# A line of reciprocal deviations: turned on VectorE before it is written, and a key product whose operands have another order

## The diff under test

The columns of `rstd` are padded to 32, and VectorE turns it in blocks of 32x32, after the fourth of its maxima, into `rstd_t`. In each of the four groups of 32 partitions 13 rows then hold 32 consecutive positions of the 13 tiles, and SyncE writes them in four transfers in place of one, so that the line has the position in the tile running fastest. `ctx_t` comes in the same order from the host, and the key product runs over plain slices.

```diff
-        rstd = two("rstd", [P, NS])
+        rstd, rstd_t = two("rstd", [P, BLOCK]), sb("rstd_t", [P, BLOCK])
...
-                sp.wait_ge(combined, c.upto(COMBINED, K_RSTD))
-                sp.dma_start(rstd_line[p].rearrange("(p t) -> p t", t=KT), rstd[p][:, 0:KT]).then_inc(line_out[p], 16)
+                sp.wait_ge(rstd_turned, c.upto(1, 1))
+                line = rstd_line[p].rearrange("(t g j) -> g t j", t=KT, j=BLOCK)
+                for g in range(P // BLOCK):
+                    sp.dma_start(line[g], rstd_t[g * BLOCK:g * BLOCK + KT, :]).then_inc(line_out[p], 16)
...
-                sp.wait_ge(line_out[p], c.loads(16))
+                sp.wait_ge(line_out[p], c.loads(16 * (P // BLOCK)))
...
+                    pool.wait_ge(rstd_turned, c.shift(-2).upto(1, 1))
...
+            def turn_rstd(c):
+                dve.wait_ge(combined, c.upto(COMBINED, K_RSTD))
+                if not c.first(1):
+                    dve.wait_ge(line_out[c.shift(-1).parity], c.shift(-1).loads(16 * (P // BLOCK)))
+                nc.vector.transpose(rstd_t[:, :], rstd[c.parity][:, :]).then_inc(rstd_turned, 1)
...
-                nc.vector.tensor_tensor(keys_t[p][:, :].rearrange("d (t p) -> d p t", t=KT)[:, :, tiles],
-                                        ct[p][:, :].rearrange("d (p t) -> d p t", t=KT)[:, :, tiles],
-                                        rstd_rows[:, :].rearrange("d (p t) -> d p t", t=KT)[:, :, tiles],
+                columns = slice(tiles.start * P, tiles.stop * P)
+                nc.vector.tensor_tensor(keys_t[p][:, columns], ct[p][:, columns], rstd_rows[:, columns],
                                         ALU.mult).then_inc(keys_done, 1)
...
                 do(maximum, b, 4)
+                do(turn_rstd, nxt)
                 do(mix, old, 1)
...
-        "ctx_t": tiled.transpose(0, 3, 2, 1).reshape(B, D, KP),
+        "ctx_t": padded.transpose(0, 2, 1),
```

More of the change, by code:

```diff
@@ L24 @@
 GROUPS = 4
+BLOCK = 32
 SHIFT_ROWS = 2
@@ L183, in build @@
         logs_done = sem("logs_done")
+        rstd_turned = sem("rstd_turned")
         keys_done = sem("keys_done")
@@ L319, in _ @@
             nc.gpsimd.memset(zeros[:, :], 0.0).then_inc(pool_consts, 1)
+            for p in range(2):
+                nc.gpsimd.memset(rstd[p][:, :], 0.0).then_inc(pool_consts, 1)
             pool.wait_ge(ident_set, 1)
@@ L322, in _ @@
                                     pattern=[[-1, P]], channel_multiplier=1).then_inc(ident_set, 1)
-            pool.wait_ge(pool_consts, 5)
+            pool.wait_ge(pool_consts, 7)
             def stand_alone():
@@ L624, in zero_half @@
                 if c.first(1):
-                    act.wait_ge(pool_consts, 5)
+                    act.wait_ge(pool_consts, 7)
                 nc.scalar.activation(half_ps, zeros[:, :], ACT.Copy).then_inc(half_zeroed, 1)
@@ L745, in query_constants @@
                 dve.wait_ge(ident_set, 2)
-                dve.wait_ge(pool_consts, 5)
+                dve.wait_ge(pool_consts, 7)
                 nc.vector.tensor_scalar(minus_ones[:, :], zeros[:, 0:P], -1.0, None, ALU.add).then_inc(q_consts, 1)
```

## The program it belongs to

```python
q = layernorm(layernorm(x), ln1_w, ln1_b)
k = layernorm(ctx, ln2_w, ln2_b)          # needs 1/sqrt(var + eps) of each of the 1601 rows of ctx
v = layernorm(ctx, ln3_w, ln3_b)
probs = softmax(einsum('bqd,bkd->bqk', q, k) / inv_scale, axis=2)
x = x + tanh(g_xattn) * layernorm(einsum('bqk,bkd->bqd', probs, v), ln4_w, ln4_b)
y = layernorm(x)
xr, xk = mu_r * y + (1 - mu_r) * prev(y), mu_k * y + (1 - mu_k) * prev(y)
x = x + tanh(g_ffn) * sigmoid(xr @ W_r.T) * (square(relu(xk @ W_k.T)) @ W_v.T)
```

## Baseline

| what | before |
|---|---|
| median of 3 runs | 369.32 us |
| the profiled execution: its own time / span of the trace | 370.93 / 369.1 us |
| mean granted TensorE clock | 0.948 |
| TensorE matmul busy | 279.5 us (76%) |
| VectorE busy | 262.6 us (71%) |
| ScalarE busy | 188.3 us (51%) |
| GpSimd busy | 129.4 us (35%) |
| key product, 32 instructions | 51.8 us, 1620 ns each |

### Its profile

How to read it: one execution, slowest core, us unless ns; L and a number is a source line. 1 busy time by engine, 2 the same in 40 slices (tenths; PEclk the granted TensorE clock), 3 DMA queues, 4 the chain that set the end, 5 groups by cost and what they waited for, 6 DMA issues and landing times.

```text
span 369.1 us, 6370 instructions
## 1 busy us (share of the span) xinstructions
PE 279.5 (76%) x1712; PEld 234.2 (63%) x1712; DVE 262.6 (71%) x630; ACT 188.3 (51%) x499; POOL 129.4 (35%) x203
## 2 busy tenths in 40 slices
PE   0012889888889797989897979888888889899633
PEld 0012668777777676777776868777777777777522
DVE  0164566879797979797888887788878796875241
ACT  0030161656565656556565745474656565756413
POOL 1041441352526171717070716244343526212010
PEclk9999969999999999989999998999999989999665
DMA  7937618261717171727272634536372703000000
GB/s 227 164 113 214 207 47 265 78 204 46 249 61 242 61 241 72 228 92 226 94 226 95 204 117 118 202 102 218 83 237 64 244 13 81 29 15 2 14 5 24
DMA packets 47554, 48.22 MB, mean 131 GB/s; under 512 B 5297, under 2 KB 43441, under 8 KB 47537
## 3 DMA queue, kind: packets, MB, share of 16 engines
q10 hardware_dynamic: 29184, 27.27, 23.5%
q1 hardware_dynamic: 18352, 20.76, 18.9%
HBM read 45.81 MB, written 2.20 MB: 130 GB/s over the span
## 4 chain that ended last, share of the span: by engine, by line
PE 61%; issue 13%; DVE 13%; ACT 8%; DMA 2%; POOL 2%; ACTq 1%; DVEq 0%; POOLq 0%
PE n_ps L473 23%; PE s_ps L425 22%; PE s_ps L408 6%; ACT probs L643 5%; DVE tops L801 4%; PE n_ps L516 3%; PE s_ps L448 3%; DVE mixed_r L898 2%; DVE joined L807 2%; DVE joined L813 2%; PE n_ps L485 2%; PE s_ps L527 1%; DMA rstd_rows<-rstd_line 1%; POOL rstd L353 1%; PE n_ps L513 1%
## 5 line engine op out<-in xcount | busy, mean ns | idle before, releaser
L473 PE MATMUL n_ps<-raw,probs 128*128 128x130 f32 (+1 forms) x832 | 127.6, 295 | 21.8 <-ACT probs L643 20.4
L473 PEld LDWEIGHTS n_ps<-raw,probs 128*128 128x128 f32 (+1 forms) x832 | 114.3, 203 | 35.7 <-ACT probs L643 27.9
L425 PE MATMUL s_ps<-q,keys_t 128*128 128x256 f32 x416 | 105.4, 389 | 6.5 <-DVE keys_t L788 6.2
L425 PEld LDWEIGHTS s_ps<-q,keys_t 128*128 128x128 f32 x416 | 75.5, 196 | 15.1 <-issue 6.5
L388 POOL TENSOR_SCALAR ve<-st 128x2 f32<-128x2 f32 x32 | 23.1, 721 | 174.9 <-DVE st L860 152.7
L643 ACT ACTIVATE probs<-s_ps,log_rstd 128x256 f32<-128x256 f32 x208 | 79.0, 488 | 9.4 <-PE s_ps L448 9.4
L801 DVE TENSOR_TENSOR tops<-tops,s_ps 128x512 f32<-128x512 f32 x80 | 54.7, 684 | 36.3 <-PE s_ps L425 35.9
L788 DVE TENSOR_TENSOR keys_t<-ct,rstd_rows 128x768 f32<-128x768 f32 (+1 forms) x32 | 51.8, 1620 | 8.4 <-DMA rstd_rows<-rstd_line 8.4
L777 DVE BATCH_NORM_STATS2 stats<-raw 128x6 f32<-128x256 f32 x112 | 42.0, 415 | 0.1
L353 POOL TENSOR_TENSOR rstd<-spread,minus_half 128x13 f32<-128x13 f32 x16 | 38.7, 2418 | 0.0
L485 PE MATMUL n_ps<-q_matrix,xt 128*128 128x129 f32 x64 | 10.3, 286 | 20.4 <-DVEq L751 20.4
(11 more groups left out here) (84 smaller groups left out, 340.7 us busy)
## 6 DMA issues: line engine op xcount, KB each, us to landing
raw<-in_ctx ACTq DMA_DIRECT2D x16, 832.0 KB, 5.7
ct<-in_ctx_t ACTq DMA_DIRECT2D x16, 832.0 KB, 5.2
rstd_rows<-rstd_line SPq DMA_DIRECT2D x16, 832.0 KB, 4.3
xq<-in_x SPq DMA_DIRECT2D x16, 128.0 KB, 3.8
xt<-in_x_t SPq DMA_DIRECT2D x16, 128.0 KB, 4.0
out_x<-result SPq DMA_DIRECT2D x16, 128.0 KB, 3.4
rstd_line<-rstd SPq DMA_DIRECT2D x16, 6.5 KB, 1.8
bc<-in_w SPq DMA_DIRECT2D x2, 64.0 KB, 8.3
```

What stands on the lines that cost most here:

```text
L425: nc.tensor.matmul(scores_at(i), keys_t[p][:, i * P:(i + 1) * P], q[p][:, :], start=i % 2 == 0, stop=True, skip_group_check=True).then_inc ...
L473: last = nc.tensor.matmul(u_ps, probs[c.parity][0:r, i, t * P:(t + 1) * P], raw[c.place][0:r, i, :], start=n == 0, stop=n == KT - 1, skip_ ...
```

## Forecast, written ahead of the run

It took the chain to run mostly over TensorE, with the line's return becoming the longer way: 9.5 us against 9.1, 6 us over 14 to 16 batches, 6.7 with the start. It predicted 376 us, range 367 to 387.

## Timing with the edit

New time over old: 1.023, so slower.

The kernel after took 379.88 us, the median of 4 runs (376.34 to 384.34), against 370.29 us before (4 runs, 368.83 to 371.32). The ratio is 1.023, with a 95% interval of 1.0139 to 1.0321: slower by about 2%. The profiled execution is the longest of the four (384.34 us, span 382.5 us), with a granted clock of 0.925 where the other three have 0.934 to 0.944; its profile is used for where time goes inside a batch, not for the total, and the clock probably cost the other three less than it shows.

A forecast was written before the change was run, and what follows sets the result against it.

The forecast's parts named there:

- The way back becomes the longer way round, by 0.4 us a batch: From the fourth maximum's start to TensorE's first values, the return through memory takes 9.5 us against 9.1.
- turning: VectorE's turning between the fourth maximum and the mix, put at 0.2 us from the 174 ns of a tiny operation.
- first product: Term after the rows' landing and before the reading of the values: 1.0 us.
- rows: Term for the rows landing, between the line's landing and the first product: 4.3 us.
- both parts of the product together: Without strides, VectorE's two product parts save at least 1.0 us a batch, 16 us of VectorE time in all.
- 1.0 + 1.8: Terms after the turning: 1.0 us for three more issues, then 1.8 us for the line landing.
- The key product is not on the path, and its relief turns into more waiting: VectorE's product is off the chain; its saving becomes more waiting for TensorE before the second and third maxima.
- The cost is 6 us over the batches: The longer return, 0.4 us a batch over 14 to 16 batches, adds 6 us.
- The start: The extra issues are also waited for at the start, taking the cost from 6 us to 6.7.
- The strongest way to be faster: Later line lands in time, 1.0 us reaches the path for half the batches: about 362 us; faster by over 1%, 0.17.

## Looking back

### Why the prediction was right in direction and size, and where it was wrong

The main cause of the outcome: the line of deviations comes back from memory too late. Counted from the fourth maximum it lands 1.6 us later than before on average (7.8 us, not 6.2), where only 0.9 us were to spare ahead of the product. In the kernel after, the chain from the fourth maximum to TensorE's first values runs through the turning, four issues, both transfers (1.30 and 4.33 us) and the product, and VectorE waits for the line in every batch, 21.1 us in all against 8.4 before (14.7 against 0.2 without the wait ahead of the very first product). With the line sent in one transfer and turned before the fourth maximum, and nothing else changed, the kernel took 363.4 us instead of 379.9.

- **The way back becomes the longer way round, by 0.4 us a batch.** Right: the stretch from the fourth maximum to the first values grew from 9.10 to 9.40 us on average, by 0.3: the first product began 0.8 us later and took 0.5 us less. The terms held too: turning 0.20 us (predicted 0.2), first product 0.96 (1.0), rows 4.3 (4.3); both parts of the product together saved 1.2 us a batch (at least 1.0). The line landed 2.5 us after its first issue, where 1.0 + 1.8 was put down.
- **The key product is not on the path, and its relief turns into more waiting.** Wrong. With the plain product alone (which leaves the keys in another order than the values need, with the same amount of work) the kernel went from 369.2 to 360.6 us, 2.4% faster. The product stands ahead of the reading of the values, and TensorE started 0.26 us after that reading ended. The trace named ScalarE's exponentials as what TensorE waited for; the first of them was done 0.9 us before it started. This was readable beforehand from three start times, and the prediction even used the same order of work for the kernel after, where the product was a term of its sum, but not for the kernel before.
- **The cost is 6 us over the batches.** Mis-sized. The product alone gave 8.6 us, so turning and transfers cost 19.3 us (360.6 to 379.9; about 17.5 by the ratios to before, 0.9756 and 1.023), not 6.7. Of the 21.9 us between the profiled executions of the two, the twelve middle batches lost 9.2 us from the fourth maximum to the first values (8.63 to 9.40 us each) and 7.0 us from there to the next fourth maximum (10.13 to 10.71), and 5.2 us had been lost before. So three things were missing. The first is what the cheaper product would have given: 0.4 us a batch was counted from 9.1 us, which had the strided product in it; without it and with the line in time the stretch takes 8.5 us. The second is the clock: TensorE's wait ahead of the values grew from 1.08 to 1.35 us on average, and in 8 of 12 batches, not 3, the granted clock then fell to half for about 3 us, which made the stretch up to the next fourth maximum 0.9 to 1.2 us longer. Against the kernel before, five such batches more are about 5 us, and these stretches together grew by 5.3 us. The third is the start.
- **The start.** Of the extra time of the profiled execution over the one before, 4.2 us had been lost before its 82nd microsecond, where under 1 us had been allowed. At the start nothing hides the way back: from the moment GpSimd had the deviations to the first product it took 6.0 us before and 8.7 us after.
- The forecast of 376 us was near 379.9 by luck: an unseen gain (8.6 us) and an undersized cost (19.3 us, not 6.7) partly cancelled.
- **The strongest way to be faster** (the line lands in time and the relief reaches the path, 362 us) did not come about in this kernel, but it is what the kernel with one transfer and the earlier turning does, at 363.4 us.

That the cost is the turning's 0.2 us ahead of the mix is ruled out: with the turning put behind the mix the kernel did not become faster (383.3 to 395.8 us). That the fall of the clock is caused by the longer wait was not tested by itself. The two go together in the profiled executions of all eight kernels: behind a wait of 0.57 to 0.61 us the clock fell in none of 42 batches, behind 0.88 to 0.97 us in none of 3, behind 1.04 to 1.09 us in 3 of 12, and behind a longer wait in 32 of 39. Single batches with equal waits fell in one case and not in another. And the profiled execution of the kernel after has a lower clock than its other three, so 8 of 12 is probably more than they had.

### What to carry to other kernels

A wait on several semaphores is read by start times, not by the name beside it: take the latest of the things waited for that ended just ahead of the start, in several batches. Here the right one was the same in 96 batches, always 0.23 to 0.26 us before the start. An instruction that feeds something much later is still on the path when, on its own engine, it stands ahead of a short instruction that another engine needs. A round trip through memory has a deadline, here with 0.9 us to spare on average; a cheaper consumer is worth its gain only if the producer is not made later by more than that, and a turning or a copy for the transfer's sake belongs where its engine waits anyway, with as few issues behind it as can be.

### What the runs showed of the hardware

- The strided product took 1501 ns for 768 elements and 1738 ns for 896, 1.85 ns for each further element; over plain slices 958 and 1074 ns, 0.91 ns for each. All operands are 4-byte numbers in SBUF; the output's step was 512 bytes, and the inputs were read in runs of 6 or 7 numbers out of 13. The Trainium skill, "SBUF — State Buffer", section "Door 1: The DMA port swizzle", says that accesses which leave a 16-byte line each time pay for it; the factor of two agrees with that, though no run here tried a smaller step or one operand alone.
- Four small transfers (1.6 KB each) went out about 0.40 us apart, and the read behind them was issued 2.52 us after the first. Behind a single transfer it was issued after 1.96 us with 16 KB, and after 1.46 us with 6.5 KB in the kernel before.
- Turning a 128x32 tile of 4-byte numbers took 204 ns.
